# Gate statistics written into the PSUM gate bank, and the 27 gate steps dealt anew over the eight slots

**Profile.** The page is one execution under the profiler, slowest core; times in us unless marked ns, Lnnn a source line. Parts: engine busy times, 40 slices in busy tenths (PEclk is TensorE's granted clock), DMA queues, the critical chain, the costliest instruction groups (busy, mean ns, idle before and its releaser), DMA issues.

```text
span 694.4 us, 21531 instructions
## 1 busy us (share of the span) xinstructions
PE 632.0 (91%) x8318; PEld 281.6 (41%) x8318; DVE 531.5 (77%) x1176; ACT 422.6 (61%) x832; POOL 396.6 (57%) x350
## 2 busy tenths in 40 slices
PE   3799899799999999999999999999988989896886
PEld 1566655444444444444444444443222223231222
DVE  3443457788788988887888888877999898988854
ACT  2355466767576776767576676767566575664542
POOL 7132432166556656656555665555766566575785
PEclk9999999999999999999999999999999999999999
DMA  6223545755566565555556655444655555463442
GB/s 144 61 66 94 124 123 135 177 135 138 122 154 153 125 151 140 126 133 139 120 141 154 147 129 123 107 119 114 150 123 122 122 123 136 102 149 85 106 107 47
DMA packets 32664, 86.22 MB, mean 124 GB/s; under 512 B 7651, under 2 KB 7827, under 8 KB 32563
## 3 DMA queue, kind: packets, MB, share of 16 engines
q1 hardware_dynamic: 32082, 84.64, 50.9%
q0 software_dynamic: 288, 0.19, 0.1%
q10 hardware_dynamic: 192, 0.01, 0.0%
HBM read 34.47 MB, written 16.78 MB: 74 GB/s over the span
## 4 chain that ended last, share of the span: by engine, by line
PE 62%; DVE 21%; issue 8%; ACT 7%; POOL 1%; DVEq 0%; ACTq 0%; POOLq 0%
PE bank L1077 24%; PE bank L1000 7%; PE bank L1063 7%; PE bank L978 5%; DVE z L812 4%; PE bank L947 4%; DVE x L716 3%; PE bank L1074 3%; DVE osb L822 2%; ACT grows L560 2%; PE bank L1049 2%; PE bank L964 2%; PE bank L923 2%; PE bank L909 2%; PE bank L1024 1%
## 5 line engine op out<-in xcount | busy, mean ns | idle before, releaser
L433 POOL TENSOR_TENSOR z<-gbs,x1d 128x512 f32<-128x512 f32 x256 | 320.8, 1275 | 212.3 <-ACT gbs L566 113.9
L1080 PE MATMUL bank<-z,ew 128*64 128x512 f32 x512 | 247.7, 607 | 0.0
L1077 PE MATMUL bank<-z,ew 128*64 128x512 f32 x512 | 247.6, 607 | 0.0
L812 DVE TENSOR_TENSOR z<-bank,x1d 128x512 f32<-128x512 f32 x256 | 163.2, 679 | 19.6 <-PE bank L1063 19.3
L566 ACT COPY gbs<-bank 128x512 f32<-128x512 f32 x256 | 140.4, 594 | 55.3 <-PE bank L1063 52.3
L1063 PE MATMUL bank<-grows,sel 64*64 64x512 f16 x1024 | 98.3, 391 | 27.9 <-DVE z L812 17.0
L424 POOL TENSOR_TENSOR xsq<-xin 128x512 f32<-128x512 f32 x64 | 65.4, 1044 | 78.3 <-DMA xin<-in_x_dram 74.4
L1077 PEld LDWEIGHTS bank<-z,ew 128*64 128x64 f32 x512 | 65.7, 138 | 105.6 <-issue 95.7
L494 ACT COPY xn<-bank 128x512 f32<-128x512 f32 x64 | 34.4, 589 | 77.0 <-PE bank L923 77.0
L671 DVE TENSOR_TENSOR xnT<-bank,rstd 128x512 f32<-128x512 f32 x64 | 41.2, 685 | 36.8 <-PE bank L909 34.6
L1063 PEld LDWEIGHTS bank<-grows,sel 64*64 64x64 f16 x1024 | 26.9, 104 | 103.4 <-issue 29.8
(11 more groups left out here) (135 smaller groups left out, 823.9 us busy)
## 6 DMA issues: line engine op xcount, KB each, us to landing
x1d<-x SPq DMA_DIRECT2D x128, 256.0 KB, 4.4
xin<-in_x_dram SPq DMA_DIRECT2D x64, 256.0 KB, 4.1
x_again<-in_x_dram SPq DMA_DIRECT2D x64, 256.0 KB, 4.1
out_dram<-osb SPq DMA_DIRECT2D x128, 128.0 KB, 2.4
k<-in_const_dram SPq DMA_DIRECT2D x1, 453.5 KB, 3.8
ew_nat<-in_L_ffn_expert_w_dram POOLq DMA_DIRECT2D x2, 64.0 KB, 6.3
sel<-in_const_sel_dram SPq DMA_DIRECT2D x1, 128.0 KB, 3.4
bk_rows<-bk_wide ACTq DMA_DIRECT2D x6, 1.0 KB, 1.7
```

The costliest lines, as they stand in the source:

```text
L433: pool.tensor_tensor(z[:, 1, i % R_Z, :], gbs[:, i % R_Z, :], x1d[:, g % 2, 1, u * NT:(u + 1) * NT], ALU.mult).then_inc(z_pool, 1)
L812: dve.tensor_tensor(z[:, 0, i % R_Z, :], bank[:, :], x1d[:, g % 2, 0, u * NT:(u + 1) * NT], ALU.mult).then_inc(taken_of(("spread", i, 0)), 1)
L1077: pe.matmul(out_bank[0:C, :], ew[:, j, :], z[:, 0, i % R_Z, :], start=False, stop=(j == PAIRS - 1), skip_group_check=True).then_inc(prod_d ...
L1080: pe.matmul(out_bank[C:P, :], ew[:, j, :], z[:, 1, i % R_Z, :], start=False, stop=(j == PAIRS - 1), skip_group_check=True).then_inc(prod_d ...
```

**Timings so far.**

| quantity | before |
|---|---|
| median of 3 runs | 696.85 us (696.65 to 698.34) |
| the profiled execution's own time, its span | 696.26 us, 694.4 us |
| granted TensorE clock, mean | 0.99 |
| busy: TensorE, its weight loads | 632.0 us (91%), 281.6 us (41%) |
| busy: VectorE, ScalarE, GpSimd | 531.5 us (77%), 422.6 us (61%), 396.6 us (57%) |
| chain that ended last: TensorE, VectorE, issue, ScalarE | 62%, 21%, 8%, 7% |

**Reference program.**

```python
def _ln_t(v, eps=1e-05):
    m = jnp.mean(v, axis=-1, keepdims=True)
    s = jnp.var(v, axis=-1, keepdims=True)
    return (v - m) / jnp.sqrt(s + eps)

def _L0_ffn_ref(x, router_w, router_b, expert_w, expert_b):
    router_probs = jax.nn.softmax(x @ router_w + router_b, axis=-1)
    top_p, top_i = jax.lax.top_k(router_probs, K)          # K = 2
    top_p = top_p / jnp.sum(top_p, axis=-1, keepdims=True)
    expert_out = jnp.einsum('bnd,edc->bnec', x, expert_w) + expert_b
    gathered = jnp.take_along_axis(expert_out, top_i[..., None], axis=2)
    return jnp.einsum('bnk,bnkc->bnc', top_p, gathered)

x = x + _L0_conv_ref(_ln_c(x), ...)
t = _to_tokens(x)
t = t + _L0_ffn_ref(_ln_t(t), ...)
```

**Patch.** Two of the five rows of `bstat` and one of the six of `gstat` go: intermediate results of the deviation (L730, L773, and both work tiles of `newton`) are written to the half of the gate bank that holds `g_all`, and the exponents' sum (L792) to columns 0 to 31 of `g_own`. The sum and its reciprocal come before `choose` instead of after it, so the wait for the second exponential moves to `less_second`; the wait for the scaled copies of the previous pair (`low_done`) moves from `scale` to `start`. The square root of the deviation moves on ScalarE from phase 0 to phase 1, and the steps by phase change as in the last line.

```diff
--- before.py
+++ after.py
@@ -208,8 +208,8 @@
         lg = sb("lg", [P, 2, QJ, NLG])
 
 
-        bstat = sb("bstat", [P, 5, QG])
-        gstat = sb("gstat", [P, 6, QG])
+        bstat = sb("bstat", [P, 4, QG])
+        gstat = sb("gstat", [P, 5, QG])
         gex = sb("gex", [P, QG, E])
         gk = sb("gk", [P, QG, E])
         gT = sb("gT", [P, QJ, P], F16)
@@ -227,6 +227,8 @@
         setup_bank = [bank[0], *misc[3:6]]
         g2 = bank[7][:, :].rearrange("p (k a e) -> p k a e", k=2, e=E)
         g_own, g_all = g2[:, 0], g2[:, 1]
+        dev_work = [bank[7][:, QG * E + QG * i:QG * E + QG * (i + 1)] for i in range(2)]
+        second_work = bank[7][:, 0:QG]
 
         identity_in = sem("identity_in")
         const_in = sem("const_in")
@@ -530,13 +532,13 @@
             def root_dev(p):
 
                 act.wait_ge(gate_dve, p * N_GATE + 4)
-                nc.scalar.activation(bstat[:, 4, :], bstat[:, 0, :], ACT.Sqrt).then_inc(dev_root, 1)
+                nc.scalar.activation(bstat[:, 3, :], bstat[:, 2, :], ACT.Sqrt).then_inc(dev_root, 1)
 
             def exponent(p):
 
                 act.wait_ge(gate_dve, p * N_GATE + 16)
                 nc.scalar.activation(gex[:, :, :], g_own, ACT.Exp).then_inc(exp_done, 1)
-                nc.scalar.activation(gstat[:, 5, :], gstat[:, 2, :], ACT.Exp).then_inc(exp_done, 1)
+                nc.scalar.activation(gstat[:, 4, :], gstat[:, 2, :], ACT.Exp).then_inc(exp_done, 1)
 
             def high(p):
 
@@ -565,7 +567,7 @@
                 upto(act, z_pool, i - R_Z + 1)
                 nc.scalar.copy(gbs[:, i % R_Z, :], bank[:, :]).then_inc(taken_of(("spread", i, 1)), 1)
 
-            gate_steps = {0: root_dev, 5: exponent, 7: high, 8: low}
+            gate_steps = {1: root_dev, 5: exponent, 7: high, 8: low}
 
             def spread_key_bias():
 
@@ -722,23 +724,23 @@
                 half = p % 2
                 mean, square = lg[:, half, :, SE:SE + S], lg[:, half, :, SE + S:SE + 2 * S]
                 first = first_wins.unsqueeze(1).to_broadcast([P, QG, E])
-                over_dev = over_experts(bstat[:, 3, :])
+                over_dev = over_experts(bstat[:, 0, :])
 
                 def start():
                     for i in range(2):
                         when_taken(dve, ("cols", 2 * p + i + L_ROUTE, 0))
-                    return dve.scalar_tensor_tensor(halves(bstat[:, 0, :]), mean, -1.0, mean, ALU.mult, ALU.mult)
+                    upto(dve, low_done, p * 2)
+                    return dve.scalar_tensor_tensor(halves(dev_work[0]), mean, -1.0, mean, ALU.mult, ALU.mult)
 
                 def rooted():
                     dve.wait_ge(dev_root, p + 1)
                     return dev[0]()
 
                 def choose():
-                    dve.wait_ge(exp_done, p * 2 + 2)
                     return dve.tensor_tensor(g_own, g_all, gex[:, :, :], ALU.mult)
 
                 def gate():
-                    return dve.tensor_tensor(g_all, g_own, over_experts(gstat[:, 4, :]), ALU.mult)
+                    return dve.tensor_tensor(g_all, g_own, over_experts(gstat[:, 3, :]), ALU.mult)
 
                 def left():
                     dve.wait_ge(high_done, p * 2 + 2)
@@ -746,7 +748,6 @@
                                              ALU.subtract)
 
                 def scale():
-                    upto(dve, low_done, p * 2)
                     return dve.tensor_tensor(by_half(g_own),
                                              lg[:, half, :, 0:SE].rearrange("p a (s e) -> p a s e", s=S),
                                              by_half(over_dev), ALU.mult)
@@ -764,15 +765,15 @@
                     return lambda: dve.tensor_tensor(values, values, over_experts(gstat[:, k, :]), ALU.subtract)
 
                 def less_second():
-                    dve.wait_ge(exp_done, p * 2 + 1)
+                    dve.wait_ge(exp_done, p * 2 + 2)
                     return less(g_all, 2)()
 
-                dev = newton(bstat[:, 3, :], bstat[:, 4, :], bstat[:, 2, :], (bstat[:, 1, :], bstat[:, 0, :]))
+                dev = newton(bstat[:, 0, :], bstat[:, 3, :], bstat[:, 1, :], dev_work)
                 steps = [
                     start,
-                    lambda: dve.tensor_tensor(halves(bstat[:, 1, :]), halves(bstat[:, 0, :]), square, ALU.add),
-                    lambda: dve.tensor_scalar(bstat[:, 2, :], bstat[:, 1, :], 0.0, EPS_FFN, ALU.max, ALU.add),
-                    lambda: dve.reciprocal(bstat[:, 0, :], bstat[:, 2, :]),
+                    lambda: dve.tensor_tensor(halves(dev_work[1]), halves(dev_work[0]), square, ALU.add),
+                    lambda: dve.tensor_scalar(bstat[:, 1, :], dev_work[1], 0.0, EPS_FFN, ALU.max, ALU.add),
+                    lambda: dve.reciprocal(bstat[:, 2, :], bstat[:, 1, :]),
                     rooted, dev[1], dev[2],
 
                     scale,
@@ -787,10 +788,10 @@
                     tied(g_all), most(g_all, 1), mask(g_all),
                     lambda: dve.tensor_tensor(g_all, g_all, gk[:, :, :], ALU.add),
 
+                    lambda: dve.tensor_scalar(second_work, gstat[:, 4, :], 1.0, None, ALU.add),
+                    lambda: dve.reciprocal(gstat[:, 3, :], second_work),
+
                     choose,
-
-                    lambda: dve.tensor_scalar(gstat[:, 3, :], gstat[:, 5, :], 1.0, None, ALU.add),
-                    lambda: dve.reciprocal(gstat[:, 4, :], gstat[:, 3, :]),
                     gate,
                     lambda: dve.tensor_tensor(g_own, g_all, over_dev, ALU.mult),
                     left]
@@ -800,7 +801,7 @@
                         dve.wait_ge(gate_dve, own + k)
                     steps[k]().then_inc(gate_dve, 1)
 
-            gates_by_phase = {8: (26, 27), 0: (0, 4), 2: (4, 9), 3: (9, 12), 4: (12, 16), 6: (16, 20), 7: (20, 26)}
+            gates_by_phase = {8: (26, 27), 1: (0, 4), 2: (4, 10), 3: (10, 12), 4: (12, 14), 5: (14, 16), 6: (16, 23), 7: (23, 26)}
 
             def product(i):
 
```

**After the run.** The edit saved 3.6% of the run time.

The kernel takes 673.3 us (median of 4 runs, 671.84 to 673.99) against 697.58 us before (4 runs, 696.65 to 698.34). The ratio is 0.9639, with a 95% interval of 0.9612 to 0.9666. The change took 24.3 us off.

A forecast was written before the change was run, and what follows sets the result against it. TensorE was taken to set the pace in the full pipeline and VectorE after 478 us. 9 us from stalls less 3 us of new waits plus 4 us of residual wait gave 10 us, or 687 us; range 679 to 695 us.

The forecast's parts named there:

- The limits of the two parts of the pipeline: TensorE sets the pace in the full pipeline; after 478 us VectorE is the limit, with TensorE waiting 17.0 us for its products.
- The stalls are waits behind GpSimd: Small all-SBUF VectorE steps taking 1.15 to 1.19 us instead of 0.18 us wait behind GpSimd's multiplications.
- A step with an operand in PSUM does not wait: VectorE steps with an operand in PSUM escape stalls near 1 us: 3 us a late pair, up to 18 us.
- Half of the late stall time counts, less 3 us of new waits: In the late part, half the VectorE stall time counts, 9 us, less 3 us of new waits.
- The new waits: Phase 6 slot gets three more steps, about 1 us, before its products and waits for both exponentials; 3 us charged.
- The 9 us for the stalls: About 1 us regained in each of six late pairs and half the stall time counted: 9 us.
- The 22 us that the prediction named as TensorE's late waits: After 478 us TensorE waits 17.0 us for VectorE's products and 4.8 us for its output adds.
- The residual wait goes, 4 us: In the full pipeline, deviation steps leave the stretch before the residual add, so TensorE's wait for it goes: 4 us.

**Why the prediction was wrong in its size.**

**The main cause.** The 24.3 us have two parts. The larger one is placement: reading the deviation's work tiles and writing the exponents' sum in the gate bank in PSUM, where these small VectorE steps do not wait for GpSimd. The changed kernel with only these tiles put back in SBUF took 689.3 us instead of 673.3 us, so placement is worth 16.0 us (7.2 us in the full pipeline, 8.2 us late). The other part is the new distribution of the steps over the slots: with all small tiles in SBUF it still took 8.3 us off by the medians, 14.6 us won in the late part and 4.4 us lost in the full pipeline. Most of that second part comes with the move of the four opening deviation steps by one slot, out of the stretch ahead of the output add and the residual adds, and with the sum a place earlier: with these two, the old distribution otherwise and SBUF tiles, the kernel took 689.8 us (17.1 us won late, 6.1 us lost full), and with the gate bank on top 675.9 us, another 14.0 us less. The rest of the new distribution brought some 2.6 us more, which the intervals of the two ratios do not quite part. Why the move wins late was read from the traces and not tried by itself.

**The limits of the two parts of the pipeline: right.** VectorE limited the late part, and 22.8 us of the gain came there. The late waits of TensorE for VectorE's products fell from 17.0 us to none, and to 2.0 us already with the new distribution and all small tiles in SBUF. This is how the loss looked before, in TensorE's timeline of one late pair:

```profile
597.15 0.41 PE L1063 MATMUL bank<-grows,sel 64*64 64x512 f16 x4 [1.40 <-DVE z L812]
...
601.93 0.41 PE L1063 MATMUL bank<-grows,sel 64*64 64x512 f16 x4 [1.48 <-DVE z L812]
602.52 0.41 PE L1063 MATMUL bank<-grows,sel 64*64 64x512 f16 x4 [0.18 <-DVE z L812]
603.12 0.41 PE L1074 MATMUL bank<-grows,eb_rows 128*64 128x512 f16 x2 [0.19 <-DVE osb L822]
```

Each of the two long waits follows a slot with stalled steps: the sum (1.15 us) before the first, the first two deviation steps (1.18 and 1.19 us) before the second.

**The stalls are waits behind GpSimd: right.** In the profiles of all eight kernels, each of the deviation steps and exponents' sums that took at least 0.15 us longer than its shortest ends within 0.07 us of the end of one of GpSimd's instructions.

**"A step with an operand in PSUM does not wait": wrong as put.** The row that the prediction took this from, 0.43 us for eight times the columns, both read and wrote the gate bank, so it could not tell the two apart. In the steps with two inputs that were tried, only the inputs count. With the second deviation step writing the gate bank but reading two tiles from SBUF it still took 876 ns in the full pipeline, and 200 ns once one input was in the gate bank. The first step of the changed kernel, which reads its SBUF tile twice and writes the gate bank, kept a mean of 854 ns in the late part. For the one-input sum, a written result in the gate bank was enough: 1134 ns to 195 ns in the full pipeline. The Trainium skill, "SBUF — State Buffer", section "Who interferes with whom", says the same: VectorE with two SBUF inputs contends with a GpSimd instruction that reads SBUF, and so does a `tensor_scalar` in a two-port mode; "VectorE: DVE Perf Modes", section "Why PSUM operands drop a tier", adds that any operand in PSUM rules that mode out. The numbers above agree with it in all three cases.

**"Half of the late stall time counts, less 3 us of new waits": this is the step that failed.** The prediction counted 18 us of late stalls on VectorE, took half of them (9 us) and gave 3 us back for the slot that gets three steps more, so it expected 6 us from the late part, which gained 22.8 us. The term that failed is the late effect of the new distribution of the steps. It was priced at a loss of 3 us, and the gain from taking the deviation steps out of their slot was looked for in the full pipeline alone. With that distribution and all small tiles in SBUF the late part gained 14.6 us. Fewer stalls explain little of this: what the deviation steps and the sum took beyond their unstalled time after 478 us, summed over the rows, was 16.5 us before, 13.3 us in that kernel and 4.4 us in the changed one. Some 5 us, by the estimate from the rows, is TensorE's clock, which stood at its lower level in three late stretches of 3.3 us in the kernel before and in none in that part of the other kernels. The remaining 6 us or so stay open in their detail. In the kernel before, the two fullest slots stood one behind the other (gate steps from 593.1 to 596.5 us and from 597.7 to 601.3 us), and TensorE's two long waits above follow them; the move empties the second. That this is the reason is an argument and not shown.

The new waits did not come: VectorE's wait for the exponentials between 478 and 640 us went from 2.1 us down to 1.3 us, and TensorE's late waits for VectorE's products, which the fuller slot should have lengthened, are gone. The 9 us for the stalls came near to what placement gained late, 8.2 us, but by luck. Placement removed 8.9 us of stalls and not 18 us, as some had gone with the move and the first step's stalls stayed, and what it removed was passed on almost whole and not by half: one stall of 0.84 us in each of six late pairs, 5.0 us, cost 4.0 us. It reached TensorE by a path that the prediction did not name. The stalled step makes a reciprocal late, ScalarE waits for that before its square root and copies the next gate rows only afterwards, and TensorE waits for the gate rows, 9.6 us in all with that stall against 5.6 us without it. The 22 us that the prediction named as TensorE's late waits left out these waits, 4.4 us before.

**"The residual wait goes, 4 us": near in size by luck, wrong in mechanism.** The full pipeline gained 2.8 us, but as the sum of 4.4 us lost by the new distribution and 7.2 us won by placement. And TensorE's wait for the residual add only went from 4.1 to 3.6 us: VectorE was done sooner and then waited for TensorE's output itself, 4.1 us in 14 waits ahead of the residual adds.

A smaller slip: of the four opening deviation steps three take 0.18 us when free, but the fourth, the reciprocal, takes 0.35 us; no term of the sum hangs on it.

**What was not seen.** The prediction looked for stalls only where the kernel before had them. At the new slot two more steps would have stalled in the full pipeline (on average 0.67 and 0.99 us over the 0.20 and 0.19 us that they take free), and the gate bank took them away before they could be seen: that is half of what placement was worth (7.3 us).

**What to carry to other kernels.**

Before small VectorE steps are moved to another slot, look at what GpSimd does in that slot: a free place may be free only because GpSimd is idle there. Where a chain of small steps must run beside GpSimd, give each step with two inputs one input in PSUM, and price a stall by the slack of its slot: here one of 0.7 us in each full-pipeline pair cost 0.6 us in all, the next one, of 1.0 us, 6.6 us more. Follow a late step along every engine that waits for it, not only to the multiplication in its own slot. And before waits on TensorE are taken as all that a change can give back, look at the granted clock in short stretches: here three stretches at the lower level, some 5 us, were hidden in its busy time and in a mean clock of 0.99.

**What the runs showed of the hardware beyond that.**

No reciprocal of 128x32 from SBUF to SBUF was ever stretched by GpSimd: all of them took 352 to 356 ns in the profiles of all eight kernels, many of them wholly beside one of its multiplications. With the deviation's first work tile alone in SBUF, for example, one began at 406.95 us and took 0.35 us while GpSimd multiplied from 406.60 to 409.10 us.

With the exponents' sum alone in SBUF it stalled in all eight pairs seen in the full pipeline, by 0.94 us each, and that part took 287.5 us against 287.6 us without the stalls.
